# Layernorm of the second and third folded attention: who normalises a tile, and in how many steps

**Profile.** One profiled execution on the slowest core, in us unless ns is written; L12 is line 12 of the kernel. 1 busy time (PEld: TensorE's weight loads), 2 busy tenths in 40 slices (PEclk: granted clock), 3 DMA queues, 4 the chain that ended last, 5 costly groups with the idle time before them and its releaser, 6 DMA issues.

```text
span 1716.4 us, 23484 instructions
## 1 busy us (share of the span) xinstructions
PE 1455.2 (85%) x7932; PEld 1107.0 (64%) x7932; DVE 1150.2 (67%) x2348; ACT 752.5 (44%) x1172; POOL 386.2 (23%) x255
## 2 busy tenths in 40 slices
PE   6888877999998799877879998998997976888555
PEld 6676766888877688865335555655655864778523
DVE  4688868656666588723665757656645656899786
ACT  1222234222222344422987986876872103323284
POOL 1244435322221355410010000000000001555302
PEclk9899988999998899989899999999998998999876
DMA  7421201000000200040000000000000010000001
GB/s 241 148 72 37 69 19 80 1 1 0 0 0 1 73 1 0 0 177 0 1 1 1 1 1 1 0 1 1 1 1 1 1 53 1 1 0 0 1 0 49
DMA packets 33380, 44.47 MB, mean 26 GB/s; under 512 B 11779, under 2 KB 29317, under 8 KB 30742
## 3 DMA queue, kind: packets, MB, share of 16 engines
q1 hardware_dynamic: 33302, 43.44, 7.7%
HBM read 41.34 MB, written 2.10 MB: 25 GB/s over the span
## 4 chain that ended last, share of the span: by engine, by line
PE 40%; issue 24%; DVE 22%; ACT 7%; POOL 5%; DVEq 1%; POOLq 0%; DMA 0%; ACTq 0%; SPq 0%
PE psum L272 7%; PE psum L274 6%; PE psum L273 6%; PE psum L1643 4%; PE psum L1692 4%; POOL f_h_lo L1202 3%; PE psum L1622 3%; DVE a_sm L734 2%; DVE a_sc L715 2%; PE psum L646 2%; PE psum L486 2%; PE psum L478 1%; PE psum L628 1%; ACT a_ring L1733 1%; ACT a_pr L813 1%
## 5 line engine op out<-in xcount | busy, mean ns | idle before, releaser
L1740 ACT ACTIVATE a_ring<-a_fT,a_txt 128x512 f32<-128x512 f32 x306 | 194.2, 712 | 2.8 <-PE psum L1643 2.8
L1923 DVE TENSOR_SCALAR a_ring<-a_fT,a_txt 128x512 f32<-128x512 f32 x310 | 128.7, 482 | 86.6 <-PE psum L1643 86.3
L1733 ACT ACTIVATE a_ring<-a_ring 128x2048 f32<-128x2048 f32 (+1 forms) x80 | 146.9, 1854 | 33.2 <-DVE a_ring L1923 32.8
L1643 PE MATMUL psum<-a_ring,a_wide 128*32 128x512 f32 x1232 | 153.6, 602 | 8.3 <-ACT a_ring L1733 5.8
L784 ACT ACTIVATE a_pT<-psum 128x512 fp32r<-128x512 f32 (+1 forms) x144 | 65.7, 490 | 210.9 <-PE psum L628 210.8
L834 POOL TENSOR_TENSOR a_pr<-a_pr,a_rs 128x1232 f32<-128x1232 f32 x48 | 108.0, 2250 | 167.4 <-DVE a_rs L738 167.4
L1789 POOL TENSOR_TENSOR rstd<-ve,mhalf 128x4 f32<-128x4 f32 x12 | 13.0, 1084 | 550.8 <-DVE ve L1878 550.8
L839 POOL TENSOR_TENSOR a_sc<-a_sc,a_mx 128x1232 f32<-128x1232 f32 x48 | 108.7, 2264 | 63.1 <-DVE a_mx L718 55.9
L1692 PE MATMUL psum<-f_wd,m_h 128*128 128x256 f32 x512 | 121.0, 379 | 0.3 <-DVE x L2003 0.2
L272 PE MATMUL psum<-a_A,a_lnT 128*128 (+2 forms) x288 | 116.6, 405 | 4.9 <-DVE a_lnT_lo L729 4.8
L272 PE MATMUL psum<-a_VO,a_pT 128*128 (+1 forms) x320 | 94.6, 296 | 30.4 <-DVE a_pT_lo L682 29.7
(11 more groups left out here) (316 smaller groups left out, 3682.8 us busy)
## 6 DMA issues: line engine op xcount, KB each, us to landing
a_fs<-in_fside SPq DMA_DIRECT2D x8, 1232.0 KB, 6.4
a_mk<-in_mask SPq DMA_DIRECT2D x4, 616.0 KB, 8.5
a_wk<-in_a_Wk SPq DMA_DIRECT2D x2, 1024.0 KB, 4.9
a_wv<-in_a_Wv SPq DMA_DIRECT2D x2, 1024.0 KB, 7.0
a_wqT<-in_a_WqT SPq DMA_DIRECT2D x2, 1024.0 KB, 9.0
a_wo<-in_a_Wo SPq DMA_DIRECT2D x2, 1024.0 KB, 10.8
x<-in_x SPq DMA_DIRECT2D x2, 1024.0 KB, 13.6
f_wg<-in_f_wg SPq DMA_DIRECT2D x1, 2048.0 KB, 8.3
```

What stands on the lines that cost most here:

```text
L1643: ins = eng.matmul(bank(RHO)[32 * q:32 * q + 32], wide[:, e, 31 - r:63 - r], ring[i % RING][:, q, :], start=k == 0, stop=r == last and e = ...
L1733: eng.activation(to[:, 0:len(ts), :], to[:, 0:len(ts), :], ACT.Tanh).then_inc(tanh_done, 1)
L1740: ins = eng.activation(to[:, q, :], fT[c % 2][:, e, :], ACT.Tanh, bias=txt[:, e, col:col + 1])
L1923: ins = eng.tensor_scalar(ring[i % RING][:, q, :], fT[c % 2][:, e, :], txt[:, e, col:col + 1], None, ALU.add)
```

**Timings so far.**

- median of 3 runs: 1720.79 us
- profiled execution: time, span: 1718.23 us, 1716.4 us
- mean granted TensorE clock: 0.935
- TensorE matmul, busy: 1455.2 us (85%)
- VectorE, busy: 1150.2 us (67%)
- ScalarE, busy: 752.5 us (44%)
- GpSimd, busy: 386.2 us (23%)
- main loop of the second attention: within 556 to 774 us
- main loop of the third attention: within 1440 to 1592 us

**Computes.**

```python
def _layernorm(x, axis=-1, eps=1e-05):
    m = jnp.mean(x, axis=axis, keepdims=True)
    v = jnp.var(x, axis=axis, keepdims=True)
    return (x - m) / jnp.sqrt(v + eps)

def _L1_xattn_ref(query_input, key_input, value_input, Wq, Wk, Wv, Wo):
    q = jnp.einsum('bsd,dhk->bshk', query_input, Wq)   # 16 heads of 64
    k = jnp.einsum('bsd,dhk->bshk', key_input, Wk)     # 77 keys
    v = jnp.einsum('bsd,dhk->bshk', value_input, Wv)
    q = q * depth ** (-0.5)
    logits = jnp.einsum('bthk,bfhk->bhft', k, q)
    weights = jax.nn.softmax(logits, axis=-1)
    ctx = jnp.einsum('bhft,bthk->bfhk', weights, v)
    return jnp.einsum('bfhk,hkd->bfd', ctx, Wo)
...
x = x + _L1_xattn_ref(_layernorm(x, axis=-1), ctx_1024, ctx_1024, ...)
```

**Modification.** In the second and third attention `lnx` is made by ScalarE from two activations: Identity with the negated mean as bias, into a new buffer `centred`, then Copy with the root as scale. It does this at the start of the body of the tile. GpSimd makes the negated mean, ahead of the root. The first attention is left as it is. The constants awaited once, at the start of the program, are 5, where they were 4.

```diff
         mv = keep("mv", [P, NT, 2])
         ve = keep("ve", [P, NT])
         rstd = keep("rstd", [P, NT])
+        minus_mean = keep("minus_mean", [P, 2])
+        minus_one = keep("minus_one", [P, 1])
         spare = keep("spare", [P, 1])
         rounder = keep("rounder", [P, 1])
         start = keep.at + 256
...
             eng.memset(ones[:], 1.0).then_inc(const_made, 1)
             eng.memset(mhalf[:], -0.5).then_inc(const_made, 1)
             eng.memset(rounder[:], ROUND).then_inc(const_made, 1)
+            eng.memset(minus_one[:], -1.0).then_inc(const_made, 1)
             eng.wait_ge(const_loaded, 32)
             eng.tensor_copy(identb[:], ident[:]).then_inc(const_made, 1)
         parts["gpsimd"].append(make_constants)
 
         def await_constants(eng):
-            eng.wait_ge(const_made, 4)
+            eng.wait_ge(const_made, 5)
             eng.wait_ge(const_loaded, 32)
         for e in ("tensor", "scalar", "vector", "gpsimd"):
             parts[e].append(await_constants)
...
 
         attention_signals = {k: sem("tile_" + k) for k in (
         "ln_stats",
+        "ln_mean",
+        "ln_centred",
         "ln_rstd",
         "ln_done",
         "lnT_ready",
...
         "out_ready",
         "x_added",
         )}
-        attention_tiles = {"tiles": 0, "sc_steps": 0, "split": 0}
+        attention_tiles = {"tiles": 0, "means": 0, "sc_steps": 0, "split": 0}
 
         def attention(L):
             nm, seg, g, n = L.nm, L.seg, L.g, L.name
...
                 s["lnx_ones"] = sem(n + "lnx_ones")
 
             LO0 = attention_tiles["split"]
+            MEAN0 = attention_tiles["means"]
             T0, SC0 = attention_tiles["tiles"], attention_tiles["sc_steps"]
             if L.fside:
                 def load_factors(eng, c):
...
 
             M, M2 = Region(shared, weights_at[names[names.index(n) + 1]][0]), Region(*weights_at[n]) if L.fside else None
             lnx = [M(n + f"lnx{i}", [P, D]) for i in range(2)]
+            if not L.fside:
+                centred = [M(n + f"centred{i}", [P, D]) for i in range(2)]
             lnT = [M(n + f"lnT{i}", [P, KT, P], F32R) for i in range(2)]
             lnT_lo = [M(n + f"lnT_lo{i}", [P, KT, P], F32R) for i in range(2)]
             sc = [(M2 or M)(n + f"sc{i}", [P, HK]) for i in range(2)]
...
                         if statistics_wanted(n):
                             eng.wait_ge(s["x_added"], T0 + T + 1)
                             statistics(eng, T)
-                    if live(t, 1, NT):
+                    if L.fside and live(t, 1, NT):
                         T, i = t - 1, 1 - u
                         eng.wait_ge(s["ln_rstd"], T0 + T + 1)
                         if has_before(T, 2):
...
                             eng.wait_ge(s["exp_done"], T0 + T - 1)
                         eng.wait_ge(s["sc_ready"], 3 * (T0 + T) + g + 1)
                         eng.activation(sc[i][:, h0 * S2:h1 * S2], psum[:, o:o + (h1 - h0) * S2], ACT.Copy).then_inc(s["sc_freed"], 1)
+                    if not L.fside and live(t, 0, NT):
+                        T, i = t, u
+                        f0 = 1 if L.biased else 0
+                        eng.wait_ge(s["ln_mean"], MEAN0 + T + 1)
+                        eng.activation(centred[i][:, f0:], x[:, bass.ds(T, 1), f0:].rearrange("p a n -> p (a n)"), ACT.Identity,
+                                       bias=minus_mean[:, i:i + 1]).then_inc(s["ln_centred"], 1)
+                        eng.wait_ge(s["ln_rstd"], T0 + T + 1)
+                        eng.wait_ge(s["ln_centred"], MEAN0 + T + 1)
+                        if has_before(T, 2):
+                            eng.wait_ge(s["lnT_ready"], T0 + T - 1)
+                        eng.activation(lnx[i][:, f0:], centred[i][:, f0:], ACT.Copy, scale=rstd[:, i:i + 1]).then_inc(s["ln_done"], 1)
                     take_scores(0)
                     take_pT(0)
                     take_pT(1)
...
                         eng.wait_ge(s["ln_stats"], 3 * (T0 + T) + 3)
                         if has_before(T, 2):
                             eng.wait_ge(s["ln_done"], T0 + T - 1)
+                        if not L.fside:
+                            eng.tensor_tensor(minus_mean[:, i:i + 1], mv[:, i, 0:1], minus_one[:], ALU.mult).then_inc(s["ln_mean"], 1)
                         eng.tensor_tensor(rstd[:, i:i + 1], ve[:, i:i + 1], mhalf[:, 0:1], ALU.pow).then_inc(s["ln_rstd"], 1)
                 pipeline(eng, NT, 6, 2, body)
             parts["gpsimd"].append(pool_main)
             attention_tiles["tiles"] += NT
+            attention_tiles["means"] += 0 if L.fside else NT
             attention_tiles["split"] += NT if L.split_out else 0
             attention_tiles["sc_steps"] += NSC * NT
             barrier()
```

**Estimate beforehand.** VectorE was taken to pace the third attention, with TensorE nearly the limit in the second. Gains of 15 and 6 us, less 1 us filling each, made about 19 us less: 1701 us, 8 times in 10 between 1690 and 1712.

**After the run.** New time over old: 0.9899, so faster.

| | before | after |
|---|---|---|
| median | 1719.82 us (4 runs, 1718.42 to 1722.74) | 1702.66 us (4 runs, 1701.3 to 1704.35) |
| profiled execution: time, span | 1718.23, 1716.4 us | 1704.35, 1702.6 us |
| mean granted TensorE clock | 0.935 | 0.936 |

The ratio is 0.9899, with a 95% interval of 0.9886 to 0.9912: 17.2 us less by the medians.

What follows compares the result with a forecast made beforehand.

Steps and rivals of the forecast that it cites:

- VectorE sets the pace of the third attention, and TensorE waits for the low part it cuts: Third attention: tiles follow every 10.3 us at VectorE's pace; TensorE idles 16.0 us in 10 waits of 100 us.
- Most of the 1.67 us is a wait for GpSimd: Third attention: VectorE's normalisation takes 1.67 us beside GpSimd's subtraction and ends just behind it, so mostly waits for it.
- The third attention gains 1.1 us in each of some 14 steady tiles, 15 us: Third attention: at most 1.6 us a tile can be won; 1.1 us taken for some 14 steady tiles, 15 us.
- a hedge that did not come true: Third attention: VectorE's next operations may meet the same GpSimd operation and wait until 1516.62, leaving about 0.9 us.
- The second attention gains 0.45 us a tile, 6 us: Second attention, where TensorE is nearly the limit itself: 0.45 us a tile taken, 6 us.
- the bound of 0.7 that the prediction had from TensorE's waits: Second attention: TensorE waits only 7.8 us in a like stretch, so at most 0.7 us a tile can be won.
- Filling each pipeline costs 1 us more: Second and third attention: filling gets longer by a handover between GpSimd and ScalarE, 1 us each.
- ScalarE does its two operations in idle time: Early in the tile: two ScalarE operations of about 0.39 us fit into its 60.1 us of idle time in 19 waits.
- The other side: ScalarE: Identity between exponentials could force two 1.3 us table loads a tile, 83 us; about 1723 us; slower overall 0.05.
- The sum: Whole kernel: both attentions' gains less the longer filling, about 19 us less, 1701 us.

**Why the prediction was right, and which of its terms were off.**

The kernel became 17.2 us faster (1719.8 to 1702.7 us), and the cause is that VectorE's normalisation of a tile (128 x 255 or 256 in float32, SBUF to SBUF, `tensor_scalar`) stood where GpSimd was running its 2.25 us subtraction, and waited for the end of it. It held VectorE for 1.66 to 2.20 us in each steady tile instead of 0.41 us, and the product on TensorE stood behind VectorE's next work. Three runs show it. With that operation put back in its place, its result unread and ScalarE still making the tile, the kernel took 1719.8 us against 1720.8 us before. With a 0.41 us operation of another kind at that place it took 1705.4 us. With no work moved to ScalarE at all, but the same operation placed where GpSimd is idle, it took 1703.6 us, the same as the change's 1702.7 us within the intervals (ratios 0.9899 and 0.9899). The change gained by taking a waiting operation out of VectorE's order, and not by sharing the arithmetic among engines.

The trace of before shows the mechanism directly: 22 of the 32 normalisations took 1.66 to 2.20 us, and every one of them ended 0.14 to 0.16 us behind a GpSimd subtraction; three of 0.76 to 1.26 us ended as closely behind another large operation of GpSimd. By the Trainium skill, SBUF — State Buffer, section "Who interferes with whom", VectorE and GpSimd share one pair of ports, `tensor_scalar` can enter a mode that takes the pair when its operands meet certain conditions, and the later of the two operations then fully blocks. The traces agree where the tile is 255 or 256 columns wide: 1.66 us or more when the normalisation began early in GpSimd's subtraction, 0.41 us without one, and the statistics 0.41 us in both cases.

Point by point:

- **VectorE sets the pace of the third attention, and TensorE waits for the low part it cuts.** Right. TensorE's wait in 100 us fell from 16.0 to 1.7 us, and its busy time rose from 84.0 to 97.8 us. That is also where the gain ends: TensorE has hardly anything left to win there.
- **Most of the 1.67 us is a wait for GpSimd.** Right, and tested by the move that kept the operation and lost the wait.
- **The third attention gains 1.1 us in each of some 14 steady tiles, 15 us.** Too little a tile, and too many tiles. The gain of a tile was cut down by a hedge that did not come true. The additions to x came every 10.08 us before (7 tiles from 1484.03 to 1554.57) and every 8.79 us after (8 tiles from 1483.78 to 1554.12), a gain of 1.28 us. The prediction let the operations that follow, the statistics and the one-column ones, meet GpSimd's subtraction and wait for it, which would have left 0.9 us. They do meet it, and do not wait: the one-column `tensor_scalar` took 0.153 to 0.156 us in all 48 cases after, 26 of them in these two attentions inside a large GpSimd operation. But only ten tiles gain as much. From the first addition to the eleventh the third attention took 100.6 us before and 88.15 us after, 12.5 us less; the last five intervals, in which the normalisations run out, won 1.2 us together. That makes 13.7 us where the prediction had 15.
- **The second attention gains 0.45 us a tile, 6 us.** Also too little: 9.37 us a tile before (10 tiles from 604.62 to 698.28), 8.76 us after (10 tiles from 609.15 to 696.74), a gain of 0.61 us, close to the bound of 0.7 that the prediction had from TensorE's waits. With 2.0 us from the last five intervals that makes 8.0 us.
- **Filling each pipeline costs 1 us more.** From the first statistics to the first addition to x the second attention took 37.33 us before and 38.27 after, the third 37.67 and 37.78. So 0.9 us once, and 0.1 us in the other.
- **ScalarE does its two operations in idle time.** Right, though they take 0.50 and 0.51 us, not the 0.39 us of the copy out of PSUM that priced them. With all of the added work and the old operation too, nothing was lost against before (1719.8 us); and the kernel without the added work, with VectorE's operation only moved, was no faster than the change (1703.6 against 1702.7 us).
- **The other side: a reload of ScalarE's function table in every tile.** It did not happen. The page after has one load in the whole program, as before:

```profile
L506 ACT ACT_TABLE_LOAD x1 | 1.3, 1283 | 27.1 <-PE psum L484 27.1
```

The Trainium skill, ScalarE: Activation LUTs, section "Table sets: the hidden batching unit", says that cheap functions, identity and copy among them, are in every set. This trace agrees: one load, of 1.3 us, serves copies, identities and exponentials.

- **The sum: 19 us less, 1701 us.** Measured 17.2 us less, 1702.66 us. By attention the prediction had 14 us for the third and 5 for the second; the stretches of the two attentions (the third's up to the end of the program) shrank by 13.4 and 7.1 us, 20.5 us together, in the one pair of profiles. The near hit is partly luck. In the third attention too small a gain of a tile met too large a number of tiles, and in the second the forecast was short by 2 us. The medians show less than the 20.5 us, since the rest of the program, in which the work does not change, took 3.6 and 3.2 us longer in the profile after. It scatters from one execution to the next: in six profiled kernels it took 567.3 to 573.0 us up to the second attention, and 707.9 to 711.3 us between. The first of these goes with TensorE's granted clock. From 260 to 280 us that was 0.77 of full speed before and 0.69 after, and the lowest, 0.66, in the kernel with the longest stretch; in the order of this clock the six kernels stand in the order of their stretches. Whether the clock makes the stretch longer, and what lowers it in one execution and not in another, was not tried. So the terms are known to about 3 us.

**What to carry to other kernels.**

Before moving work off an engine, compare the same operation's length in two places of the trace: one group here ran at 0.40 us in some tiles and 1.7 to 2.2 us in others, and those long ones all ended about 0.15 us behind a GpSimd operation. Then the cheap remedy is to place it where GpSimd is idle, which here gave the same 1.0% as two operations on ScalarE, one on GpSimd and two more buffers of a tile's width. What such a step could win here was bounded by the waits of the engine that comes next, TensorE's 16.0 us in 100, not by the busy time taken away. And it is won only in the tiles in which the pipeline is full: ten of the 16 here.

**What was not expected of the hardware.**

- A one-column `tensor_scalar` in float32, from SBUF to SBUF, does not wait beside a running GpSimd operation (0.15 us from 1493.63, with GpSimd busy from 1492.25 to 1494.50, in the kernel after), while one of 255 columns at such a moment takes 1.68 us. The one-column memset just ahead of it (0.06 us) does not wait either.
- ScalarE's two new activations of 256 float32 columns, from SBUF to SBUF and with a bias or a scale per row, took 0.50 and 0.51 us, where its plain copy of as many columns out of PSUM takes 0.38 us. Which of the differences (the place of the source, the operand per row, or the type written, float32 against rounded float32) makes the 0.12 us was not tried.
